# Guard and Newton products as folds of interleaved pairs, one more ScalarE square, the halo copy of k on GpSimd, and a new order of all blocks

## What was changed

`ss` and the new buffers `half_sq` and `step1` hold pairs along their last axis, and three VectorE operations become reductions over such a pair: the clamp is a maximum over (sum of squares, 1e-24), and two of the three Newton operations are products over a pair. ScalarE computes half the square of the first root itself. The third Newton operation is a tensor_scalar. `k_halo` moves from ScalarE to GpSimd. Three semaphores of the set-up are merged into one. The blocks of every engine's step and of the draining lists stand in a new order; the arguments of `at` shift by one on some engines because the step begins elsewhere. ScalarE's draining list loads three activation tables fewer. The draining lists are left out here except for GpSimd's and ScalarE's.

```diff
-            ss0, ss = buf("ss0", [P, 2 * UH]), buf("ss", [P, 2, 2 * UH])
-            lns, r0 = buf("lns", [P, 2 * UH]), buf("r0", [P, 2, 2 * UH])
+            ss = buf("ss", [P, 2 * UH, 2])
+            lns = buf("lns", [P, 2 * UH])
+            half_sq, step1 = buf("half_sq", [P, 2, 2 * UH, 2]), buf("step1", [P, 2, 2 * UH, 2])
             r1, r = buf("r1", [P, 2 * UH]), buf("r", [P, 2, 2 * UH])
...
-            init, zeros, hb_ones, gap_zero = sem("init"), sem("zeros"), sem("hb_ones"), sem("gap_zero")
+            init, zeros = sem("init"), sem("zeros")
...
+                    pool.wait_ge(init, 1)
+
+                    def k_halo(u):
+
+                        after(pool, kb_ready, u.g - 2)
+                        after(pool, s_mm, u.g - 2)
+                        nc.gpsimd.tensor_scalar(kb[:, u.half, :, 0:WIN], kb[:, u.half, :, P:P + WIN], decay, None, ALU.mult)\
+                            .then_inc(halo_ready, 1)
...
                     def step(at):
-                        run(k_normal, at(2))
-                        run(low_and_tables, at(0))
-                        run(x_low, first_half(at(0)))
-                        run(q_sine, at(1))
-                        run(p_normal, at(3))
-                        run(q_normal, at(1))
                         run(k_sine, at(1))
+                        run(k_normal, at(1))
+                        run(low_and_tables, at(-1))
+                        run(x_low, first_half(at(-1)))
+                        run(q_sine, at(0))
+                        run(k_halo, at(0))
+                        run(p_normal, at(2))
+                        run(q_normal, at(0))
                     pipeline(step, -1, N_UNITS)
 
-                    k_normal(unit(60)); q_sine(unit(61)); p_normal(unit(59)); k_sine(unit(61)); q_normal(unit(61))
-                    k_normal(unit(61)); p_normal(unit(60)); own_normal(0); own_normal(1); p_normal(unit(61)); own_normal(2)
-                    own_normal(3); own_normal(4)
+                    k_sine(unit(61)); k_normal(unit(61)); p_normal(unit(60)); own_normal(0); own_normal(1)
+                    p_normal(unit(61)); own_normal(2); own_normal(3); own_normal(4)
...
-                    def k_halo(u):
-
-                        act.wait_ge(init, 1)
-                        after(act, kb_ready, u.g - 2)
-                        after(act, s_mm, u.g - 2)
-                        nc.scalar.activation(kb[:, u.half, :, 0:WIN], kb[:, u.half, :, P:P + WIN], ACT.Copy, scale=decay)\
-                            .then_inc(halo_ready, 1)
...
+                        act.wait_ge(init, 1)
...
                     def qk_root(u):
                         after(act, ss_ready, u.g)
-                        after(act, r0_ready, u.g - 1)
-                        nc.scalar.activation(lns[:, :], ss[:, u.half, :], ACT.Ln, scale=R_SCALE ** 2).then_inc(ln_done, 1)
+                        after(act, r0_ready, 2 * (u.g - 1) + 1)
+                        nc.scalar.activation(lns[:, :], half_sq[:, u.half, :, 0], ACT.Ln, scale=R_SCALE ** 2).then_inc(ln_done, 1)
                         after(act, ln_done, u.g)
                         after(act, r_ready, u.g - 2)
-                        nc.scalar.activation(r0[:, u.half, :], lns[:, :], ACT.Exp, scale=-0.5).then_inc(r0_ready, 1)
+                        nc.scalar.activation(step1[:, u.half, :, 1], lns[:, :], ACT.Exp, scale=-0.5).then_inc(r0_ready, 1)
+                        after(act, r0_ready, 2 * u.g)
+                        nc.scalar.activation(half_sq[:, u.half, :, 1], step1[:, u.half, :, 1], ACT.Square, scale=R_SCALE * math.sqrt(0.5))\
+                            .then_inc(r0_ready, 1)
...
                     def step(at):
-                        run(k_halo, at(1))
-                        run(exp_set, fed(at(8)))
+                        run(p_copy, at(4))
+                        run(exp_set, fed(at(9)))
+                        run(x_high, first_half(at(0)))
+                        run(xn_copy, fed(at(8)))
+                        run(q_copy, at(2))
+                        run(exponent, at(3))
+                        run(o_copy, at(5))
+                        run(k_copy, at(2))
+                        run(qk_root, at(1))
+                        run(v_copy, at(1))
+                        run(ffn_root, fed(at(7)))
+                        run(gelu_set, fed(at(8)))
+                        run(gelu, fed(at(8)))
+                        run(w_high_part, at(0))
                         run(q_square, at(0))
                         run(k_square, at(0))
-                        run(exponent, at(2))
-                        run(x_high, first_half(at(-1)))
-                        run(q_copy, at(1))
-                        run(xn_copy, fed(at(7)))
-                        run(p_copy, at(3))
-                        run(o_copy, at(4))
-                        run(k_copy, at(1))
-                        run(qk_root, at(0))
-                        run(gelu_set, fed(at(7)))
-                        run(v_copy, at(0))
-                        run(ffn_root, fed(at(6)))
-                        run(gelu, fed(at(7)))
-                        run(w_high_part, at(-1))
                     y_copy()
                     pipeline(step, -1, 1)
                     y_fold_copy()
                     pipeline(step, 1, N_UNITS)
 
-                    k_halo(unit(61)); o_copy(unit(58)); exponent(unit(60)); q_copy(unit(61)); xn_copy(unit(55))
-                    p_copy(unit(59)); own_exponent(0); k_copy(unit(61)); gelu_set(unit(55)); gelu(unit(55))
-                    exp_set(unit(55)); p_copy(unit(60)); o_copy(unit(59)); exponent(unit(61)); own_exponent(1)
-                    own_p_copy(0); ffn_root(unit(57)); o_copy(unit(60)); own_exponent(2); own_p_copy(1); xn_copy(unit(57))
-                    p_copy(unit(61)); own_exponent(3); gelu_set(unit(57)); gelu(unit(57)); exp_set(unit(57)); own_p_copy(2)
-                    ffn_root(unit(59)); o_copy(unit(61)); own_exponent(4); xn_copy(unit(59)); own_p_copy(3)
-                    ffn_root(unit(61)); gelu_set(unit(59)); gelu(unit(59)); exp_set(unit(59)); xn_copy(unit(61))
-                    own_p_copy(4); gelu_set(unit(61)); gelu(unit(61)); exp_set(unit(61))
+                    p_copy(unit(58)); exp_set(unit(53)); exponent(unit(59)); q_copy(unit(60)); k_copy(unit(60))
+                    qk_root(unit(61)); ffn_root(unit(55)); v_copy(unit(61)); o_copy(unit(57)); exponent(unit(60))
+                    o_copy(unit(58)); xn_copy(unit(55)); q_copy(unit(61)); own_exponent(0); p_copy(unit(59))
+                    k_copy(unit(61)); gelu_set(unit(55)); gelu(unit(55)); exp_set(unit(55)); own_exponent(1)
+                    p_copy(unit(60)); exponent(unit(61)); o_copy(unit(59)); own_p_copy(0); ffn_root(unit(57))
+                    own_exponent(2); o_copy(unit(60)); own_p_copy(1); xn_copy(unit(57)); p_copy(unit(61)); own_exponent(3)
+                    gelu_set(unit(57)); gelu(unit(57)); own_p_copy(2); exp_set(unit(57)); ffn_root(unit(59))
+                    own_exponent(4); o_copy(unit(61)); xn_copy(unit(59)); own_p_copy(3); ffn_root(unit(61))
+                    gelu_set(unit(59)); gelu(unit(59)); xn_copy(unit(61)); own_p_copy(4); gelu(unit(61))
...
+                        last.then_inc(zeros, 1)
 
                     nc.vector.memset(pT[:, :, :, :, :, :], 0.0).then_inc(zeros, 1)
-                    nc.vector.memset(hb[:, FK - 1, :], 1.0).then_inc(hb_ones, 1)
+                    nc.vector.memset(hb[:, FK - 1, :], 1.0).then_inc(zeros, 1)
+                    nc.vector.memset(ss[:, :, 1], 1e-24)
...
-                        nc.vector.tensor_reduce(ss0[:, :], sq[:, :].rearrange("p (h d) -> p h d", d=DH), AX.X, ALU.add)\
+                        nc.vector.tensor_reduce(ss[:, :, 0], sq[:, :].rearrange("p (h d) -> p h d", d=DH), AX.X, ALU.add)\
...
                     def guard(u):
                         after(dve, ss_sum, u.g)
                         after(dve, nt_half, u.g - 2)
-                        nc.vector.tensor_scalar(ss[:, u.half, :], ss0[:, :], 1e-24, None, ALU.max).then_inc(ss_ready, 1)
+                        nc.vector.tensor_reduce(half_sq[:, u.half, :, 0], ss[:, :, :], AX.X, ALU.max).then_inc(ss_ready, 1)
...
-                            after(dve, r0_ready, u.g)
+                            after(dve, r0_ready, 2 * u.g + 1)
                             after(dve, r_ready, u.g - 1)
-                            nc.vector.tensor_tensor(r1[:, :], r0[:, h, :], r0[:, h, :], ALU.mult).then_inc(nt_sq, 1)
+                            nc.vector.tensor_reduce(r1[:, :], half_sq[:, h, :, :], AX.X, ALU.mult).then_inc(nt_sq, 1)
...
-                            nc.vector.scalar_tensor_tensor(out=r1[:, :], in0=r1[:, :], scalar=-0.5 * R_SCALE ** 2,
-                                                           in1=ss[:, h, :], op0=ALU.mult, op1=ALU.mult).then_inc(nt_half, 1)
```

(87 more changed lines are left out.)

## What the kernel has to compute

```python
l2norm = lambda t: t / jnp.maximum(jnp.linalg.norm(t, axis=-1, keepdims=True), 1e-12)
for i in range(DEPTH):                       # DEPTH = 6, D = 128, 16 heads of 64, window 32
    x = attn_layer(shift_tokens(x), Wqkv[i], q_scale[i], k_scale[i], Wo[i]) + x
    x = ffn_layer(shift_tokens(x), ln_g[i], ln_b[i], W1[i], b1[i], W2[i], b2[i]) + x

# attn_layer: q, k, v = split(x @ Wqkv)
#   q = l2norm(q) * qs; k = l2norm(k) * ksc; rotary with scale on q and k
#   each window of 32 queries sees its own 32 keys and the 32 before them
#   softmax(8 * q k^T, masked) v, then @ Wo
```

## Where the time went without the edit

| what | value |
|---|---|
| median of 3 runs | 673.37 us (673.04 to 743.27) |
| the profiled execution | 676.33 us, its slowest core's span 674.5 us |
| TensorE (PE) busy | 630.9 us, 94% of the span |
| VectorE (DVE) busy | 564.3 us, 84% |
| ScalarE (ACT) busy | 543.9 us, 81% |
| GpSimd (POOL) busy | 465.7 us, 69% |
| chain of work that ended last | PE 53%, ACT 12%, issue 6% |

### Its profile

How to read it: one execution, slowest core, us unless ns; L and a number is a source line. 1 busy time by engine, 2 the same in 40 slices (tenths; PEclk the granted TensorE clock), 3 DMA queues, 4 the chain that set the end, 5 groups by cost and what they waited for, 6 DMA issues and landing times.

```text
span 674.5 us, 28255 instructions; the slowest of 8 cores (667.1 to 674.5 us)
## 1 busy us (share of the span) xinstructions
PE 630.9 (94%) x10953; PEld 512.4 (76%) x10953; DVE 564.3 (84%) x1418; ACT 543.9 (81%) x1162; POOL 465.7 (69%) x468
## 2 busy tenths in 40 slices
PE   3599998779999999999999999999999999999897
PEld 1267798557778888888888888888888888888686
DVE  6647365799999889989999899998999988889983
ACT  2505543578789999999999999999999999999766
POOL 2494000699987888888888888888888866777420
PEclk9857999799999999999999999999999999999999
DMA  7430000243343322443225332253322422222200
GB/s 194 84 112 2 2 4 7 71 122 83 97 130 100 97 64 66 132 122 95 67 65 154 101 95 66 65 159 95 98 64 65 128 65 65 65 68 66 60 6 17
DMA packets 41585, 54.30 MB, mean 80 GB/s; under 512 B 12266, under 2 KB 19182, under 8 KB 41454
## 3 DMA queue, kind: packets, MB, share of 16 engines
q1 hardware_dynamic: 41454, 52.50, 29.1%
HBM read 19.64 MB, written 0.33 MB: 30 GB/s over the span
## 4 chain that ended last, share of the span: by engine, by line
PE 53%; ACT 12%; issue 6%; POOL 0%; DVE 0%; ACTq 0%; DVEq 0%; POOLq 0%
PE psum L1664 7%; PE psum L1584 6%; PE psum L1678 6%; PE psum L1552 5%; PE psum L1543 5%; PE psum L1545 4%; PE psum L1544 4%; PE psum L1559 4%; PE psum L1636 3%; PE psum L1647 3%; ACT pT L1228 2%; PE psum L1624 2%; ACT L1166 2%; ACT ge L1158 2%; PE psum L1719 1%
## 5 line engine op out<-in xcount | busy, mean ns | idle before, releaser
L1081 POOL TENSOR_TENSOR qkn<-rc,r 128x512 f32<-128x512 f32 x62 | 64.7, 1044 | 53.1 <-DVE r L1466 53.1
L1543 PE MATMUL psum<-wqkv_hi,xs_hi 128*128 128x512 f32 x186 | 91.4, 492 | 3.0 <-ACT vtok L1266 1.5
L1343 DVE TENSOR_TENSOR rc<-psum,tab 128x512 f32<-128x512 f32 x124 | 82.3, 664 | 7.0 <-ACT sq L1191 3.4
L1343 DVE TENSOR_TENSOR rs<-psum,tab 128x512 f32<-128x512 f32 x124 | 84.1, 678 | 0.0
L1115 POOL TENSOR_TENSOR rc<-rc,rs 128x512 f32<-128x512 f32 x62 | 79.5, 1282 | 4.9 <-DVE rs L1343 4.9
L1087 POOL TENSOR_TENSOR rc<-rc,rs 128x512 f32<-128x512 f32 x62 | 79.6, 1284 | 0.1
L1584 PEld LDWEIGHTS psum<-kb,qb 64*32 64x32 f32 x3968 | 58.9, 107 | 25.1 <-issue 25.1
L1129 POOL TENSOR_TENSOR e<-e,rden 128x512 f32<-128x512 f32 x62 | 64.8, 1045 | 17.4 <-DVE rden L1433 17.4
L1411 DVE TENSOR_REDUCE ss<-sq 128x16 f32<-128x1024 f32 x62 | 74.9, 1208 | 0.0
L1545 PE MATMUL psum<-wqkv_hi,xs_lo 128*128 128x512 f32 x186 | 74.4, 400 | 0.0
L1544 PE MATMUL psum<-wqkv_lo,xs_hi 128*128 128x512 f32 x186 | 73.9, 397 | 0.0
(11 more groups left out here) (215 smaller groups left out, 1679.5 us busy)
## 6 DMA issues: line engine op xcount, KB each, us to landing
v<-vtok SPq DMA_DIRECT2D x186, 128.0 KB, 2.4
stage<-in_L_ffn_Wqkv SPq DMA_DIRECT2D x36, 256.0 KB, 3.7
v<-vtok SPq DMA_DIRECT2D x124, 64.0 KB, 2.0
wo_sb<-in_L_ffn_Wo SPq DMA_DIRECT2D x6, 512.0 KB, 5.0
w_sb<-in_L_ffn_W SPq DMA_DIRECT2D x6, 341.0 KB, 4.2
xtok<-in_hidden SPq DMA_DIRECT2D x1, 768.0 KB, 6.0
consts<-in_constants SPq DMA_DIRECT2D x1, 768.0 KB, 12.8
w_sb<-in_L_ffn_W SPq DMA_DIRECT2D x6, 128.0 KB
```

The costliest lines, as they stand in the source:

```text
L1343: last = nc.vector.tensor_tensor(out, by_head, tab[:, u.layer % 2, i, u.t:u.t + 1, :].rearrange("p t (f d) -> p t f d", f=2) .broadcast_to ...
L1543: nc.tensor.matmul(out_bank, xs_hi[:, u.slot, :], wqkv_hi[:, lb, c], start=True, stop=False)
```

## A guess before measuring

TensorE was taken to bound the pipeline between 200 and 612 us, with gains only in drain and fill: 673.4 - 2 - 1.5 = about 670 us, range 662 to 677 us, with 0.88 for within 2%.

## On the chip

About level: a run takes 0.36% more time than it did.

| | before | after |
|---|---|---|
| median | 674.24 us (7 runs) | 676.18 us (7 runs) |
| ratio of after to before | | 1.0036, 95% interval 1.0023 to 1.0048 |
| the profiled execution | 676.33 us, span 674.5 us | 675.94 us, span 674.1 us |
| fill: scores of unit 0 to scores of unit 10 | 76.76 us | 77.99 us |
| pair of units, steady part | 16.54 us | 16.74 us |

The kernel became 0.36% slower, a small change but one clear of the measurement. Two executions of the kernel before (743 us) and one of the kernel after (682 us) fell in a slower state of the chip, and the ratio leaves them out. The last three rows are worked out from the starts of the scores matmuls in the two traces, as medians of the eight cores; the pair is the way from unit 10 to unit 60 divided by 25.

A forecast was written before the change was run, and what follows sets the result against it.

The forecast's parts named there:

- The steady part has only 2.2 us to give: Between 200 and 612 us TensorE is busy for 409.84 of 412 us, so other engines' gains can save only 2.2 us.
- The new order counted as 0: Moved changes between kinds of matmul on TensorE may cost or save 0.1 us a unit; counted as 0.
- A gain of 1.5 us while the pipeline fills: In the fill, with TensorE idle 9.1 us, a shorter chain from squares to root brings 1 to 2 us.
- A gain of 2 us from three table loads fewer at the end: In the drain ScalarE loads three tables less, 3 x 1283 ns, of which half is counted, 2 us.
- The strongest way to the other side: GpSimd's halo copy delays each of 62 units by 0.3 us: 19 us, 692 us; chance 0.06 for over 2% slower.
- The folds: On VectorE a fold over 32 elements, 200 to 250 ns, replaces the Newton step's 449 ns product, off the path.

## Looking back

### Why the prediction of 670 us was wrong

The prediction was 670 us, about 4 us less than before; measured was 0.36% more, 676.18 us. Its range of 662 to 677 us and the forecast of less than 2% either way held, the direction did not.

**The main cause.** In every pair of units of the steady part (from the scores of unit 10 to those of unit 60, 25 pairs) TensorE waits twice for ScalarE where it did not before. A pair grew from 16.54 to 16.74 us, and the steady part by 25 x 0.20 = 5.0 us.

- The larger wait comes from the new order of ScalarE's step. The copy of q out of PSUM now stands behind a table load of 1.28 us, and TensorE's turn of k, which needs that copy, starts 0.23 us late in one unit of two; 0.20 us of that stay in the pair. With the table loads of the steps left out of the changed kernel, and Identity in the place of Gelu, this wait was gone, the pair fell from 16.74 to 16.52 us and the time from 676.2 to 670.6 us.
- The smaller one comes from the one more square on ScalarE. It stands in a chain: turn of k on TensorE, then copy of k, logarithm, exponential, square and copy of v on ScalarE, then TensorE's next projection of q, which needs the bank that the copy of v empties. The chain had 0.15 us of slack in one unit of two, and the square lengthens it by 0.22 to 0.25 us. Left out of the changed kernel, the pair fell by 0.08 us to 16.66 us and the time to 673.8 us, level with before (ratio 1.0008); the pair is still longer than before then, and a draining part that is 3.9 us shorter makes up for it.

Against the two, the new order took away a wait of the scores for the copy of k, 0.11 us a pair on average. The operations also cost time without the new order: all of them in the old order gave a pair of 16.72 us and 678.8 us, and the square alone, added to the kernel before with nothing reading its result, gave 16.86 us and 681.9 us against 673.5 us (1.38% more). So the operations lengthen the steady part in either order, the square above all, and the new order brings a wait of its own.

**The steady part has only 2.2 us to give, whatever the other engines gain or lose.** This is the step that failed. It is true that little could be won there, 2.2 us of 412. But the prediction read from the sums of busy time (VectorE 373, ScalarE 391, GpSimd 338 of 412 us, all below TensorE's 410) that the three cannot cost anything. The sum says nothing of where the slack is. ScalarE had become lighter by 5.5 us in this stretch, and TensorE still waited for it.

**The new order counted as 0.** The prediction allowed 0.1 us a unit either way and took nothing; this term failed too. In the steps the new order adds 0.20 us a pair by the late copy of q and saves 0.11 us by the earlier copy of k. TensorE's own order neither costs nor saves: the fastest pairs before, which wait for nothing, take 16.41 us, and the common pair of the changed kernel, 16.71 us, less its two waits of 0.20 and 0.08 us is 16.43 us. The old operations in the new order were not run. An estimate from two runs of the changed kernel, 16.74 us plus 0.15 us for the halo copy back on ScalarE and less 0.08 us for the square, is 16.81 us; by it the new order would cost without the new operations as well.

**A gain of 1.5 us while the pipeline fills, from a shorter chain to the root.** The way to the scores of unit 10 became 1.2 us longer. GpSimd was already busy for 67.80 of the 75 us from 125 to 200 us, and the added copy of the preceding window's keys (the halo copy) took 604 ns and not the 461 ns of another operation of its size. With the halo copy put back on ScalarE in the changed kernel, the fill fell from 77.99 to 74.61 us, 2.15 us less than before. So a gain of the size that was forecast was there, and the move of the copy took it away. What brings the gain, the new order or the changed operations, was not separated.

**A gain of 2 us from three table loads fewer at the end.** The way was right, the size too small: the end, from the scores of unit 60 on, fell from 53.25 to 49.40 us, and the new draining lists alone, in the otherwise unchanged kernel, gave 3.57 us and a time 0.54% lower. Whether the three loads or the new order of the lists give it is open.

**The strongest way to the other side was GpSimd's halo copy, which would make each unit reach TensorE 0.3 us late.** It was the wrong engine. With this copy moved back to ScalarE the pair grew from 16.74 to 16.89 us.

**The folds.** The reductions over pairs were expected at 200 to 250 ns and took 176 to 186 ns. VectorE's four small groups fell from 55.1 to 38.9 us between 200 and 612 us, and with the changed operations in the old order VectorE's busy time fell by about as much, from 372.68 to 356.65 us. In the new order it was 372.80 us, so the new order took that back. In neither order did it make the kernel faster, as VectorE was not what TensorE waited for in the steady part.

### What to carry to other kernels

Before an operation is added to an engine that is not the fullest one, follow the engine's program order from the release by the bottleneck to the next thing the bottleneck waits for, and compare that chain with the bottleneck's own work in the same stretch; the sum of busy time cannot stand in for it. The same holds for a reordering: ask what now stands ahead of each result that the bottleneck needs, a table load above all. Where matmul records overlap, measure start to start over many repetitions of the loop: with the changed operations in the old order TensorE's busy share stayed at 99.5% while each pair became 0.18 us longer. And price a move of work from one engine to another at both: taking the halo copy off ScalarE gave about 3.8 us in the steady part and putting it on GpSimd took 3.4 us while the pipeline fills.

### What the runs showed of the hardware

A small ScalarE operation costs more than its record when the next one depends on it: 0.22 us recorded, 0.25 us from start to start (the logarithm and the exponential of the kernel before, 356.58 and 356.83 us). The Trainium skill, "ScalarE: Activation LUTs", section "What ACT_TABLE_LOAD costs", gives 186 ns + 0.833 ns an element for an activation with immediate scale and bias; an estimate by it for 16 elements is 199 ns, a little below the 217 to 219 ns that the exponential and the square take on average here.

A switch of tables costs 1.30 us here and no more: in the kernel after, the load starts at 352.99 us and the cast behind it at 354.29 us, and the copy ahead ended at 352.97 us. The same section of the Trainium skill states 1283 ns for the load, which agrees, and about 1380 ns more for a drain, which this trace does not show; the measurement decides.

The product of 16 elements that the change replaced took 449 ns on average, though another two-input operation of its size took 175 ns. In the kernel before, one such product of VectorE ends with GpSimd's multiplication, at 349.06 and 349.02 us:

```profile
348.20 0.86 DVE L1449 TENSOR_TENSOR r<-r 128x16 f32<-128x16 f32 x1
```

```profile
347.98 1.04 POOL L1129 TENSOR_TENSOR e<-e,rden 128x512 f32<-128x512 f32 x1
```

It is so each time: 27 of the 62 products took 0.45 to 1.06 us, and each ended about 0.03 us after the GpSimd instruction that it had started beside. The other 35 ran beside a GpSimd instruction for less than 50 ns, or beside none, and took 0.16 to 0.17 us.

The Trainium skill, "SBUF — State Buffer", section "Who interferes with whom", says that a VectorE instruction with two SBUF inputs contends with a GpSimd instruction that reads SBUF, and that a reduction never does on trn2. The trace agrees: the fold in its place took 176 ns on average, and each of the 62 between 173 and 186 ns.
